# A latent-attention layer on Trainium2: who adds the rotated dimensions of the scores, TensorE or GpSimd and TensorE

**Profile.** The page is one execution under the profiler, slowest core; times in us unless marked ns, Lnnn a source line. Parts: engine busy times, 40 slices in busy tenths (PEclk is TensorE's granted clock), DMA queues, the critical chain, the costliest instruction groups (busy, mean ns, idle before and its releaser), DMA issues. The chain is left out here.

```text
span 640.1 us, 9386 instructions; the slowest of 8 cores (636.4 to 640.1 us)
## 1 busy us (share of the span) xinstructions
PE 491.7 (77%) x3418; PEld 415.0 (65%) x3418; DVE 443.7 (69%) x783; ACT 297.9 (47%) x535; POOL 176.4 (28%) x167
## 2 busy tenths in 40 slices
PE   3779999886999765566788739896678578888793
PEld 2679998885799644444567737775677454544693
DVE  3778899986578867565737838999746785664453
ACT  3555565563377444666847621000033256667431
POOL 0222133955023615213411127455001310000001
PEclk9999999997999957787879967899788698999998
DMA  8498410000011200212002110010000100200000
GB/s 230 137 264 172 113 50 2 13 14 25 1 36 59 79 12 17 75 49 67 26 13 63 50 50 1 25 51 25 1 22 22 51 1 25 75 1 1 0 2 34
DMA packets 12429, 31.24 MB, mean 49 GB/s; under 512 B 2400, under 2 KB 4832, under 8 KB 12000
## 3 DMA queue, kind: packets, MB, share of 16 engines
q1 hardware_dynamic: 10560, 25.27, 14.4%
q0 software_dynamic: 1536, 4.72, 2.1%
q10 hardware_dynamic: 288, 0.66, 0.4%
HBM read 27.75 MB, written 2.88 MB: 48 GB/s over the span
## 5 line engine op out<-in xcount | busy, mean ns | idle before, releaser
L567 POOL TENSOR_SCALAR all_lut_bit<-all_lut_buffers 128x384 uint8<-128x384 bf16 (+1 forms) x36 | 44.5, 1235 | 119.5 <-DVE all_lut_buffers L546 86.1
L524 ACT ACTIVATE all_lut_buffers<-all_lut_low_bit,all_lut,all_lut_steps 128x384 f32<-128x384 bf16 x96 | 66.3, 704 | 10.2 <-DVE all_lut_buffers L546 10.1
L546 DVE COPY_PREDICATED all_lut_buffers<-all_lut_bit,all_lut_buffers 128x384 f32<-128x384 uint8 x84 | 65.0, 775 | 2.7 <-ACT all_lut_buffers L524 1.4
L692 POOL TENSOR_TENSOR all_rstd<-all_mean_var,all_eps 128x2 f32<-128x2 f32 x16 | 3.3, 206 | 214.8 <-DVE all_mean_var L682 214.6
L1492 ACT ACTIVATE a_probs<-banks 128x1024 f32<-128x1024 f32 (+1 forms) x48 | 45.9, 956 | 24.7 <-PE banks L1379 14.3
L1576 DVE TENSOR_REDUCE a_q_pad<-banks 128x4 f32<-128x1024 f32 x32 | 38.5, 1222 | 18.8 <-PE banks L1361 18.5
L832 PE MATMUL banks<-all_xT,f_act 128*128 128x256 f32 x280 | 45.1, 293 | 3.4 <-DVE all_xT L742 3.4
L1337 PE MATMUL banks<-all_ident,a_q_pad 128*128 128x128 f32 x128 | 24.3, 325 | 28.5 <-ACT a_kT L1483 14.7
L832 PE MATMUL banks<-all_xT,f_mul 128*128 128x256 f32 x280 | 43.3, 286 | 0.0
L832 PEld LDWEIGHTS banks<-all_xT,f_act 128*128 128x128 f32 x280 | 38.3, 195 | 4.7 <-DVE all_xT L742 4.4
L1337 PEld LDWEIGHTS banks<-all_ident,a_q_pad 128*128 128x128 f32 x128 | 17.5, 165 | 34.6 <-ACT a_kT L1483 16.4
(11 more groups left out here) (230 smaller groups left out, 1282.6 us busy)
## 6 DMA issues: line engine op xcount, KB each, us to landing
all_shared<-in_a_q SPq DMA_DIRECT2D x4, 512.0 KB, 9.9
a__26112_54<-in_a_out SPq DMA_DIRECT2D x3, 512.0 KB, 13.8
all_shared<-in_f_act SPq DMA_DIRECT2D x1, 1024.0 KB, 7.1
all_shared<-in_f_mul SPq DMA_DIRECT2D x1, 1024.0 KB, 10.2
all_shared<-in_f_down SPq DMA_DIRECT2D x1, 1024.0 KB, 12.7
a__26112_54<-in_f_act SPq DMA_DIRECT2D x2, 512.0 KB, 7.6
a__26112_54<-in_f_mul SPq DMA_DIRECT2D x2, 512.0 KB, 8.1
a__26112_54<-in_f_down SPq DMA_DIRECT2D x2, 512.0 KB, 5.9
```

Of the source, the lines that this page charges most:

```text
L524: self.nc.scalar.activation(self.leaf(c, v), self.low_bit[:, c % 2], ACT.Identity, scale=self.steps[:, v:v + 1], bias=self.lut[:, 2 * v:2 ...
L546: dve.copy_predicated(to, self.bit[:, c % 2, 3 - bit], of).then_inc(self.merged, 1)
L567: pool.tensor_scalar(to, of, self.THRESHOLDS[k], None, ALU.is_ge).then_inc(self.compared, 1)
```

**Old kernel.**

| | before |
|---|---|
| time, median of 3 runs (lowest to highest) | 644.77 us (643.43 to 645.09) |
| profiled execution: its own time, and its span on the slowest core (core 7) | 641.95 us, 640.1 us |
| PE busy | 491.7 us (77%) |
| DVE busy | 443.7 us (69%) |
| ACT busy | 297.9 us (47%) |
| POOL busy | 176.4 us (28%) |
| mean granted TensorE clock, core 7 (share of full speed) | 0.902 |
| the third attention on core 7 | about 380 to 463 us of the span |

**Task.**

```python
def _L2_attn_ref(h_t, ...):
    cq = h_t @ Wc + bc
    q = (cq @ Wcq + bcq).reshape(b, s, H, DH)          # H = 16, DH = 16
    qr = _rope((cq @ Wqr + bqr).reshape(b, s, H, DRH)) # DRH = 8
    q = jnp.concatenate([q, qr], axis=-1)
    ckv = h_t @ Wckv + bckv
    k = (ckv @ Wck + bck).reshape(b, s, H, DH)
    kr = _rope((h_t @ Wkr + bkr).reshape(b, s, H, DRH))
    k = jnp.concatenate([k, kr], axis=-1)
    v = (ckv @ Wv + bv).reshape(b, s, H, DH)
    scores = jnp.einsum('bsid,bsjd->bsij', q, k) * SCALER
    attn = jax.nn.softmax(scores, axis=-1)
    out = jnp.einsum('bsij,bsjd->bsid', attn, v).reshape(b, s, DKQV)
    return out @ Wo + bo
```

**Change tried.** GpSimd's addition of the upper four rotated dimensions onto the lower four is taken out, with its semaphore. TensorE now waits for both halves of GpSimd's products directly and adds eight rotated slices by identity matmuls where it added four, into the same bank and at the same place in the schedule.

```diff
-    rope_made, rope_ready = m_.sem("rope_made"), m_.sem("rope_ready")
+    rope_made = m_.sem("rope_made")
...
-            pe.wait_ge(rope_ready, n + 1)
-            for d in range(CHUNK // 2):
-                last = pe.matmul(bank, consts["ident"], prod_rope[:, n % 2, d], start=False, stop=d == CHUNK // 2 - 1,
+            pe.wait_ge(rope_made, 2 * n + 2)
+            for d in range(CHUNK):
+                last = pe.matmul(bank, consts["ident"], prod_rope[:, n % 2, d], start=False, stop=d == CHUNK - 1,
                                  skip_group_check=True)
             last.then_inc(scores_ready, 1)
...
-
-            pool.wait_ge(rope_made, 2 * n + 2)
-            first = prod_rope[:, n % 2, 0:CHUNK // 2]
-            pool.tensor_tensor(first, first, prod_rope[:, n % 2, CHUNK // 2:], ALU.add).then_inc(rope_ready, 1)
```

**Effect.** Change in run time: +0.59%.

The kernel took 648.08 us (median of 4 runs, 647.67 to 648.27) against 644.15 us before (median of 4, 643.43 to 645.09). The ratio is 1.0059, with a 95% interval of 1.0042 to 1.0077: 3.9 us slower.

The account below looks back on a forecast made before the run. The prediction took TensorE to set the end in the first sequence, and VectorE's gain to become a wait for TensorE in the second: 3.5 + 0.3 = 3.8 us on 644.77 gives 648.5 us, range 646.2 to 650.3.

Parts of the forecast that it names:

- That TensorE sets the end in the first sequence: Tiles 0 and 1: TensorE adds slices without pause up to VectorE's maximum; eight more records per tile end them 3.5 us later.
- That a gain for VectorE in the first sequence is lost: First sequence: VectorE's gain, similar to the second's, is lost because tile 1's maximum waits for TensorE.
- That GpSimd's addition had been costing VectorE 2.0 us in the second sequence: Tile 3: weight piece beside the addition takes 2.99 us, alone 1.02; without the addition VectorE should be about 2.0 us earlier.
- That in the second sequence this gain turns into a wait for TensorE: Tile 3's scores come 3.0 us later, at 445.9 against VectorE's former 445.57, so the sequence costs 0.3 us more.
- The wait of 0.51 us for tile 2's addition: Second sequence: TensorE no longer waits 0.51 us for tile 2's addition, set against its 3.5 us of added records.
- The sum, 3.5 + 0.3 = 3.8 us: Whole kernel: both sequences' costs added, taking 644.77 to 648.5 us, 0.6% slower.
- The other side: Both sequences: VectorE's freed 2.0 us counts in each and slack absorbs some TensorE cost: 3.5 - 4.0 = -0.5 us, 644.3 us.

**Why the prediction was right.**

The main cause of the 3.9 us is TensorE's added matmuls in the first sequence of this attention. With that sequence alone changed, the kernel took 3.4 us more (ratio 1.0052, interval 1.0036 to 1.0069); with the second sequence alone changed the time was the same within 1.4 us (ratio 1.0000, 0.9979 to 1.0021), though as many matmuls were added.

**That TensorE sets the end in the first sequence, and eight more records for each of its two tiles cost 3.5 us there.** Right. Tile 1's maximum came 3.46 us later as a median of the eight cores, and the sixteen records of a tile took 3.45 to 3.47 us in the chain, twice the 1.74 us of eight. The granted TensorE clock of these slices was 1.00, the higher of its levels (2.4 GHz), before the change (from 396 to 409 us on core 7) and after it, as the windows of core 7 after the change show (us, busy of PE, PEld, DVE, ACT and POOL with instructions, then the granted clock, the DMA share and GB/s):

```profile
396.00:412.00 16.00, 13.75 (x64) 11.77 (x62) 9.31 (x12) 0.83 (x2) 4.52 (x4) 1.00 0.09 25
423.00:448.00 25.00, 23.51 (x123) 20.04 (x121) 21.62 (x28) 1.38 (x3) 12.63 (x8) 1.00 0.18 48
```

**That a gain for VectorE in the first sequence is lost.** Right. Tile 0's maximum came 1.8 us earlier (16.49 against 18.32), because a weight piece of VectorE no longer ran beside GpSimd's addition, but VectorE then stood idle for 6.00 us ahead of tile 1's maximum, waiting for TensorE, where it had waited 0.52 us before:

```profile
409.78 0.42 DVE L1924 TENSOR_REDUCE a_neg_max<-banks 128x16 f32<-128x256 f32 x1 [6.00 <-PE banks L1797]
```

**That GpSimd's addition had been costing VectorE 2.0 us in the second sequence.** Right, and it is the part of this change that a count of instructions does not show. The addition did not lie on the chain of waits, but the weight piece beside it took 2.99 us, and 1.02 us with the addition gone. With the addition taken out and no matmul added (four rotated dimensions left out of the scores), tile 3's maximum came 2.12 us earlier and the kernel took 3.2 us less (ratio 0.9951, 0.9930 to 0.9972). The Trainium skill has the rule for such a pair in "SBUF — State Buffer", section "SBUF: two separate sides": a VectorE operation with two SBUF inputs and a GpSimd operation that reads SBUF exclude each other for the whole instruction, whichever starts first. The weight piece has two tensors in SBUF as inputs, and the trace agrees: it started after the addition (438.48 against 438.11) and lasted until 0.8 us after the end of the addition (438.48 + 2.99 against 438.11 + 2.54), nearly its length alone.

**That in the second sequence this gain turns into a wait for TensorE, for 0.3 us net.** Right in mechanism, small in size. The maximum of tile 3 waited 2.48 us for TensorE where it had waited for nothing, and came 0.65 us later beyond the first sequence's 3.46 (0.57 us with the second sequence alone changed). The two parts do not add: matmuls alone moved tile 3's maximum by +4.54 us and the addition's removal alone by -2.12, together 2.4, and the change moved it by 4.11. So 1.7 of the 2.1 us that VectorE was given were lost again. Of the 0.65 us, then, about 0.3 were forecast.

Some 0.2 us more arise between the two sequences: sixteen transposes of tile 0's weighted values took 3.27 us before and 3.47 after, in the chain, and VectorE's next products waited for them. The granted clock of these transposes was 0.57 before and 0.54 after. The rows of core 7 are from the chain after, then the windows of these transposes before and after:

```profile
412.92 3.47 PE banks L1814 x16
...
416.49 4.49 DVE a_big L1951 x2
```

```profile
411.98:415.25 3.27, 3.27 (x18) 3.27 (x19) 3.14 (x4) 0.00 (x0) 0.00 (x0) 0.57 0.00 0
```

```profile
412.92:416.39 3.47, 3.47 (x18) 3.47 (x19) 3.15 (x4) 0.00 (x0) 0.00 (x0) 0.54 0.00 0
```

After the change, cores 3, 4 and 6 did not have this delay: VectorE's next products began 6.4 us behind tile 1's maximum there (6.7 on core 7, and 6.4 to 6.5 before), and from tile 1's maximum to tile 3's these cores took 0.3 to 0.4 us more than before, close to the forecast.

The last 0.1 us lies in TensorE's own work. The wait of 0.51 us for tile 2's addition, which the forecast counted as time given back, was one of the weight load. The matmuls behind it began 0.70 us after those ahead of them, and 0.43 us after them with the change, so that ending the wait gave them back 0.27 us. Core 7 before, then after:

```profile
431.45 0.59 PE L1793 MATMUL banks<-a_some,all_ident 128*128 128x256 f32 x2
...
432.15 1.99 PE L1797 MATMUL banks<-a_big,all_ident 128*128 128x256 f32 x8
```

```profile
432.59 0.59 PE L1793 MATMUL banks<-a_some,all_ident 128*128 128x256 f32 x2
...
433.02 3.62 PE L1797 MATMUL banks<-a_big,all_ident 128*128 128x256 f32 x16
```

From the first of these rows to the end of tile 3's rotated slices (442.92 before, 447.13 after) TensorE took 3.1 us more (14.54 against 11.47), where the forecast had 3.0.

**The sum, 3.5 + 0.3 = 3.8 us.** The stage itself came out at 4.1 us (58.09 to 62.20 at tile 3's maximum), and 0.6 us of it came back behind the stage: from that maximum to the end of the core it was 194.6 us before and 194.0 after. So the table's medians give 3.5 us, from one execution of each kernel, and the timed runs 3.9 us, with an interval of 2.7 to 5.0. That the forecast's 3.8 us lies 0.1 from the measured 3.9 is partly luck: two small errors of opposite sign, well inside that interval. The forecast of 648.5 us (the sum is 648.57) lies 0.4 us above the measured 648.08 because it stood on 644.77 us, a median of three runs, where four runs give 644.15.

The medians also hide that the cores do not pay alike. On cores 4 and 6, the slowest after the change (645.6 and 646.3 us), tile 1's maximum came 4.2 and 4.1 us later (25.54 and 25.49 us, against 21.38 and 21.36 before). On core 6 the plain slices of tile 0 took 7.35 us at a granted clock of 0.73, on core 7 6.67 us at 0.81. The added matmuls alone do not bring this about: core 6 shows it too (22.04 us) with the second sequence alone changed, where the first is as before.

The time behind the stage moved in every variant by some tenths to 1.5 us though nothing in it was changed. The granted clock moved as well: in the 34 us behind tile 3's maximum it was 0.80 on core 7 before, and 0.90 with the addition taken out and no matmul added, where that part took 193.0 us against 194.5. Before, then without the addition:

```profile
445.57:479.57 34.00, 22.34 (x147) 20.81 (x148) 22.01 (x36) 6.60 (x15) 2.21 (x4) 0.80 0.04 10
```

```profile
441.03:475.03 34.00, 21.75 (x159) 20.04 (x160) 23.44 (x39) 7.68 (x18) 2.21 (x4) 0.90 0.04 11
```

No run held the clock and all else fixed, so this cause is not shown.

**The other side, that VectorE's freed 2.0 us would count in each sequence and slack would take up some of TensorE's 3.5 us, for 644.3 us in all.** It failed in both sequences. In the first VectorE's freed time could not count, as TensorE's scores of tile 1 ended the wait; in the second 1.7 of the 2.1 us were lost again to the wait for TensorE.

**What to carry to other kernels.**

Before work is moved from an idle engine to a busy one, read at each place which engine ends the next wait: here the same edit cost 3.4 us in one half of the stage and nothing that could be measured in the other. An instruction that is off the chain can still hold up one that is on it; look for an instruction whose duration differs between two places (2.99 and 1.02 us) and for what ran beside it. And a gain on one engine and a cost on another do not add up: the later of the two sets the end, so count them as a maximum at each hand-over.

**What the runs showed of the hardware that was not expected.**

VectorE's long weight piece is not bound to GpSimd's addition as such. With the change, GpSimd's bias additions moved up beside VectorE's first weight pieces, and on cores 2 and 7 the piece took 1.36 us instead of 1.02 (core 7):

```profile
398.68 1.85 POOL L1980 TENSOR_TENSOR all_x_all<-all_x_all,a_out_bias 128x256 f32<-128x256 f32 x2
...
399.98 1.36 DVE L439 SCALAR_TENSOR_TENSOR f_act<-all_lut_buffers,all_halves 128x768 fp32r<-128x768 f32 x1
```

It ended 0.8 us after GpSimd's instruction (399.98 + 1.36 against 398.68 + 1.85), as the piece beside the addition did. So the delay follows what remains of GpSimd's instruction, and the shorter ones here (0.9 us each, against 2.5 us for the addition) cost VectorE less.

Nor is it always the same VectorE instruction that is held up. In the kernel that keeps the addition and has eight slices, GpSimd's addition of tile 1 on core 7 starts just ahead of L436, the comparison before the weight piece, which reads one tensor and a column of constants. The comparison took 2.68 us, where it takes 0.61 elsewhere, and the weight piece behind it 1.36; together that is about what the two took before (0.99 and 2.99 us). This kernel on core 7:

```profile
402.60 2.35 POOL L2007 TENSOR_TENSOR a_big<-a_big 128x1024 f32<-128x1024 f32 x1
402.68 2.68 DVE L436 TENSOR_SCALAR all_lut_buffers<-all_lut_buffers,all_halves 128x768 bf16<-128x768 f32 x1
```

VectorE's reduction L1914 ran beside GpSimd's products (L2002) at 1.96 to 2.02 us in every tile on core 7, whether these covered it in part or in whole, and so was not seen to be held up; no run has it alone.
